# Group 0 of each attention by chunks of 512 tokens: loads, maxima and placing of a fused transformer kernel

## The chip, the cores and the metric

The kernel runs on one core of one Trainium2 chip. The metric is the device time in microseconds of one launch; three runs of the kernel before took 2192.34 us in the median (2191.07 to 2195.93).

## The reference

A stack of blocks works on x of 2 x 1024 x 256 (float32), one row of the batch at a time: attention A (16 heads of 16, projections with low-rank additions, rotary positions), a gated network with weights from a table, attention B (32 heads of 8 with a forget gate), the same network, attention C (16 heads of 16, with biases), a ternary network, a scan, and the ternary network again. What the change touches is the attention:

```python
Q, K, V = ...                     # (b, heads, s, d); A rotates Q and K
scores = einsum('bhqd,bhkd->bhqk', Q, K) * scale
# B alone: scores += c[:, :, :, None] - c[:, :, None, :],
#          c = cumsum(log_sigmoid(x @ Wf.T + bf)) along the tokens
scores = where(causal, scores, -inf)
out = einsum('bhqk,bhkd->bhqd', softmax(scores), V)
```

## The kernel before

Each engine has its own queue of instructions, written out by hand, with semaphores between them. For each row of the batch three segments `attention_segment` run (attA, attB, attC), then `last_segment`. An attention first projects: eight jobs (`JOBS`, 512 tokens each) of Q or K. Group 0 needs the first four: Q and K of chunk 0 (tokens 0 to 511), then of chunk 1. Each job's result is split into three bfloat16 parts (`cast_hi` and `cast_mid` on ScalarE, `first_rest` and `last_rest` on VectorE), stored to DRAM (`store`, L1055), and later loaded in another layout (`load(g)`, L1066 and L1068, nine DMAs), in which the contraction over parts and head channels fills up to 99 partitions. Three buffers `pt` hold the parts of a job, so `cast_hi(n)` waits for the store of job n - 3. All of these DMAs are issued by SyncE in one queue. `load(0)` waits until the first four jobs are stored and stands in front of the stores of jobs 4 to 7.

Heads are worked on in groups of four (4 groups in A and C, 8 in B). Each group has two passes. Pass 1 (`pass1`, L1167, and `maxima`, L1375) computes the scores in 38 blocks of up to 512 columns, each reduced by VectorE to row maxima (`PASS1`: 27 blocks over keys 0 to 511, of which the first 11 are for queries 0 to 511, then 11 over keys 512 to 1023). `minus_max` negates the maxima and splits them in three parts, `turn_max` (TensorE, L1227) transposes them, `keep_max` (VectorE, L1396) copies them, and `place` (SyncE, L1089) brings them as three further rows of `aug_q` in the arena. Pass 2 (`pass2`, L1187, and the exponentials on ScalarE, L1354) computes the scores transposed and with the maxima already subtracted, in 12 steps `PASS2`: four for chunk 0, eight for chunk 1. `values` (L1206) multiplies with V, `turn_out` and `normalise` end a chunk.

The order of the work around the change is written out by hand: `ORDER` mixes jobs and value tiles (`token_values`, L1253) and ends with all 38 maxima of group 0, the last two value tiles among them. Then group 0's maxima are turned and placed, with 6 maxima of group 1 (`EARLY`) beside that. In the loop `DEAL` puts the other maxima of group g + 1 (and the first six of g + 2) at four places of each step of group g. Up to the loop the blocks use six PSUM banks (`p1_bank`), in it two; pass 2 uses four. In B `gate_logs` (ScalarE) and `gate_sums` (VectorE, L1449 to L1462) compute c; it is stored in three parts behind `load(0)` (L1073) and read back (L1075) as three rows of `aug_k`. In C VectorE adds the bias of V (`biased_values`, L1441).

Of the kernel before, what the change touches and what calls it, by code (L numbers as in the profile page):

```python
# [21 lines left out]
BF16 = mybir.dt.bfloat16  # L22
I32 = mybir.dt.int32
ACT = mybir.ActivationFunctionType
# [67 lines left out]
def build(nc, io, out, upto=99):  # L92
    old = []
    with ExitStack() as ctx:
# [19 lines left out]
        nm = sb("nm", [P, GH, TILES])  # L114
        nres = sb("nres", [P, GH, TILES])
        mparts = sb("mparts", [P, 3, GH, TILES], BF16)
        mT = sb("mT", [P, 2, P], BF16)
# [5 lines left out]
        bf = sb("bf", [32, 1])  # L123
        bqk = sb("bqk", [P, 2, KD])
# [60 lines left out]
        aug_q = arena_q[:].bitcast(BF16).rearrange("p (s h t) -> p s h t", s=SLOTS, h=GH)  # L185
        aug_k = arena_k[:].bitcast(BF16).rearrange("p (s h t) -> p s h t", s=SLOTS, h=GH)
# [9 lines left out]
        parts_d = nc.dram_tensor("parts_scratch", [2, KD, 3, P, SEQ], BF16, kind="Internal").ap()  # L196
        cparts_d = nc.dram_tensor("gates_scratch", [3, 32, SEQ], BF16, kind="Internal").ap()
# [55 lines left out]
        def prologue():  # L253
            with Phase(nc, old) as ph:
# [65 lines left out]
                def _(pool):  # L320

                    pool.memset(idx[:, KD * 2 * INTER + (IT - 1) * DIM:NL], 0).then_inc(idx_clear, 1)
                    pool.memset(onesf[:], 1.0)
                    pool.memset(row_no[:], 0.0).then_inc(idx_clear, 1)
# [14 lines left out]
                def _(dve):  # L339
# [57 lines left out]
                    dve.wait_ge(ld_small, 16 * N_SMALL)  # L397
                    lo.dve_mask(dve)
# [560 lines left out]
        DEAL = [[[] for _ in range(4)] for _ in PASS2]  # L959
        EARLY = 0  # L960
        for b in range(len(PASS1)):
            due = (b + 1) / len(PASS1) - AHEAD
            ahead = 1 if due > 0 else 2
            EARLY += ahead == 2
            at = min(i for i, e in enumerate(ends) if e > due + ahead - 1 - 1e-9)
            DEAL[at // 4][at % 4].append((ahead, b))
        last = max(i for i in range(4 * len(PASS2)) if (1, len(PASS1) - 1) in DEAL[i // 4][i % 4])
        TURN_MAX = last + TURN_LAG

# [6 lines left out]
        for n in range(1, len(JOBS) + 1):  # L976
# [7 lines left out]
            ORDER += {4: [("v", 0)], 5: [("v", 1), ("v", 2)], 6: [("v", 3)], 7: [("v", 4)], 8: [("v", 5)]}.get(n, [])  # L984
        rest = [("v", 6), ("v", 7)]
        for b in range(len(PASS1)):
            ORDER.append(("max", b))
            if b % 3 == 2 and rest:
                ORDER.append(rest.pop(0))
# [729 lines left out]
```

## Time and profile before

| | us |
|---|---|
| median of three runs | 2192.34 |
| the profiled execution | 2190.88 |
| its span | 2189.2 |
| TensorE busy (matmuls) | 1881.5 (86%) |
| VectorE busy | 1467.1 (67%) |
| ScalarE busy | 1058.1 (48%) |
| mean of the granted TensorE clock | 0.915 |
| the 1216 reductions to maxima (L1375) | 749.8 |
| the 768 exponentials (L1354) | 587.4 |

The busy shares are means over stages with different limits. The rows below therefore follow one attention (A of row 0 of the batch, 129 to 323 us of the span) in order of time, with B (from 395 us) and C (from 798 us) where they differ. Row 1 of the batch repeats the three from 1165 us on.

### The profile page before, as it was taken

The numbers are of one execution on the slowest core, as the hardware profiler recorded it, in microseconds if no ns is written. First come the engines' busy times: TensorE is split into PE (matmuls) and PEld (weight loads), VectorE is DVE, ScalarE is ACT, GpSimd is POOL, SyncE is SP. The second block draws the span as 40 slices with busy tenths as digits, with TensorE's granted clock in tenths as the row PEclk, the third lists the DMA queues.
The fourth block names the chain that finished last, engine by engine and source line by source line (L and its number), as shares of the span: only waits on it lengthen the run. The fifth ranks groups of instructions, "written<-read, shape, count | busy, mean of one in ns | idle before, by whom it ended". The sixth has DMA issues, their size and how long they took to land. (4 is left out here: it accounts for less than half of the span.)

```text
span 2189.2 us, 31568 instructions
## 1 busy us (share of the span) xinstructions
PE 1881.5 (86%) x11664; PEld 1031.1 (47%) x11664; DVE 1467.1 (67%) x3002; ACT 1058.1 (48%) x1825; POOL 159.0 (7%) x137
## 2 busy tenths in 40 slices
PE   7677999789999897997776899978999988799777
PEld 5533437434444563436462343743444466343556
DVE  6768836478885457848766783547888545783876
ACT  5333563425666441565343256342566644256534
POOL 0310000000000000004131000000000000000413
PEclk9778999969999997998988799996999999699898
DMA  6037000331110116100013600043110012700001
GB/s 208 26 71 123 3 7 36 89 75 30 18 17 2 41 43 118 17 1 1 6 43 90 107 2 19 23 89 75 32 17 17 2 41 50 120 8 1 0 9 41
DMA packets 48994, 94.17 MB, mean 43 GB/s; under 512 B 9864, under 2 KB 42296, under 8 KB 43384
## 3 DMA queue, kind: packets, MB, share of 16 engines
q1 hardware_dynamic: 48832, 92.07, 19.5%
q8 instruction: 95, 1.56, 0.3%
q14 instruction: 67, 0.55, 0.1%
HBM read 67.70 MB, written 23.56 MB: 42 GB/s over the span
## 5 line engine op out<-in xcount | busy, mean ns | idle before, releaser
L1375 DVE TENSOR_REDUCE mx<-ps 128x1 f32<-128x512 f32 (+3 forms) x1216 | 749.8, 660 | 164.1 <-PE ps L1171 102.1
L1354 ACT ACTIVATE probs<-ps 128x1024 f32<-128x1024 f32 (+3 forms) x768 | 587.4, 810 | 348.6 <-PE ps L1190 247.4
L1167 PE MATMUL ps<-arena_k,arena_q 83*128 83x512 bf16 (+7 forms) x1536 | 477.0, 361 | 68.1 <-DMA arena_k<-parts_scratch 27.9
L1187 PE MATMUL ps<-arena_q,arena_k 99*128 99x512 bf16 (+7 forms) x1536 | 401.7, 331 | 14.9 <-ACT probs L1354 7.4
L1167 PEld LDWEIGHTS ps<-arena_k,arena_q 96*128 96x128 bf16 (+1 forms) x1536 | 140.9, 104 | 434.1 <-DVE mx L1375 312.7
L1206 PE MATMUL ps<-probs,v_aug 128*9 128x512 f32 (+7 forms) x3072 | 322.3, 492 | 0.0
L1187 PEld LDWEIGHTS ps<-arena_q,arena_k 99*128 99x128 bf16 (+1 forms) x1536 | 149.8, 99 | 143.4 <-ACT probs L1354 57.1
L1190 PE MATMUL ps<-masks,idb 128*128 128x128 bf16 x1024 | 202.8, 223 | 0.0
L1171 PE MATMUL ps<-masks,idb 128*128 128x128 bf16 (+2 forms) x704 | 190.4, 270 | 0.0
L672 ACT ACTIVATE sd<-var 128x1 f32<-128x1 f32 x144 | 29.2, 203 | 229.0 <-DVE var L625 229.0
L1405 DVE RECIPROCAL rec<-ps 128x16 f32<-128x16 f32 x64 | 16.1, 251 | 158.0 <-PE ps L1217 158.0
L1190 PEld LDWEIGHTS ps<-masks,idb 128*128 128x128 bf16 x1024 | 102.1, 100 | 10.9 <-issue 0.6
L473 PE MATMUL ps<-hits,diag 128*128 128x512 f32 (+1 forms) x288 | 74.0, 419 | 29.6 <-DVE hits L388 24.6
L1206 PEld LDWEIGHTS ps<-probs,v_aug 128*17 128x17 f32 (+1 forms) x3072 | 48.7, 92 | 96.3 <-issue 68.3
L1354 ACT ACT_TABLE_LOAD x6 | 7.7, 1283 | 167.8 <-PE ps L1190 167.8
L1110 POOL MEMSET v_aug<- 128x128 f32 (+1 forms) x6 | 2.4, 399 | 1165.0 <-POOLq L88 1146.4
L812 PE MATMUL ps<-x_hi,w1T 128*128 128x512 f32 x128 | 62.9, 491 | 24.9 <-DVE attn_tok L852 10.6
L580 PE MATMUL ps<-idf,xn 128*128 128x128 f32 x256 | 53.5, 297 | 33.7 <-DVE xn L633 25.1
L763 DVE TENSOR_TENSOR attn_tok<-ps,attn_tok 128x512 f32<-128x512 f32 (+1 forms) x48 | 33.1, 690 | 72.7 <-ACT attn_tok L752 72.7
L741 PE MATMUL ps<-lx_hi,wL_hi 128*128 128x512 f32 (+1 forms) x192 | 77.6, 404 | 3.9 <-ACT lx_hi L678 3.9
L1171 PEld LDWEIGHTS ps<-masks,idb 128*128 128x128 bf16 x704 | 75.9, 108 | 8.7 <-issue 1.4
L1431 DVE TENSOR_TENSOR u_sb<-probs,attn_tok 128x512 f32<-128x512 f32 x36 | 24.8, 690 | 82.2 <-ACT attn_tok L1299 82.0
(179 smaller groups left out, 2933.8 us busy)
## 6 DMA issues: line engine op xcount, KB each, us to landing
parts_scratch<-attn_tok SPq DMA_DIRECT2D x36, 384.0 KB, 3.1
arena_q<-parts_scratch SPq DMA_DIRECT2D x96, 128.0 KB, 7.3
wL_lo<-wlo_scratch SPq DMA_DIRECT2D x4, 2144.0 KB, 7.8
arena_k<-parts_scratch SPq DMA_DIRECT2D x16, 384.0 KB, 6.8
arena_q<-parts_scratch SPq DMA_DIRECT2D x96, 64.0 KB
parts_scratch<-un SPq DMA_DIRECT2D x12, 384.0 KB, 3.0
arena_k<-parts_scratch SPq DMA_DIRECT2D x16, 256.0 KB, 8.6
arena_k<-parts_scratch SPq DMA_DIRECT2D x32, 128.0 KB, 9.7
```

What stands on the lines that cost most here:

```text
L473: mm = pe.matmul(ps[:, 3 * part + b, 0:m], diag[:, q % 4, part, :], hits[:, q % 3, b * CHUNK:b * CHUNK + m], start=(v == 0), stop=(v == LU ...
L580: tr = pe.transpose(ps[:, 4 + t % 2, at:at + P], src[:, t % 3, k * P:(k + 1) * P], idf[:])
L741: mm = pe.matmul(ps[0:r, bank(n) + g, :], gate_up(wp)[:, k, g * INTER + i * P:g * INTER + i * P + r], xp[:, k, tok], start=(at == 0), stop ...
L763: dve.tensor_tensor(h_ring[0:r, n % 4, :], ps[0:r, bank(n) + 1, :], h_ring[0:r, n % 4, :], ALU.mult).then_inc(h_ready, 1)
L812: mm = pe.matmul(ps[:, bank(n), :], w1T[:, k, m * P:(m + 1) * P], xp[:, k, c * CHUNK:(c + 1) * CHUNK], start=(i == 0), stop=(i == len(part ...
L1167: mm = pe.matmul(bank[:, h, :], aug_q[0:rows1, s, h0 + h, t * P:(t + 1) * P], aug_k[0:rows1, s, h0 + h, half * CHUNK:half * CHUNK + n], st ...
L1171: mm = pe.matmul(bank[:, :, n - P:n], idb[:], mask_q.unsqueeze(1).to_broadcast([P, per, P]), start=False, stop=True, skip_group_check=True)
L1187: mm = pe.matmul(ps[:, bank, 0:N], aug_k[0:rows2, s, h, j * P:(j + 1) * P], aug_q[0:rows2, s, h, q0:q0 + N], start=True, stop=(j < 4 * c))
L1190: mm = pe.matmul(ps[:, bank, 0:P], idb[:], mask_k, start=False, stop=True)
L1206: mm = pe.matmul(ps[32 * h:32 * h + M, ACC, q0 - c * CHUNK:CHUNK], vh[:, j, g * GH + h, :], probs[:, 2 * (step % 2) + h // 2, h % 2, 0:N], ...
L1354: act.activation(probs[:, i % 4, :, 0:N], ps[:, b:b + 2, 0:N], ACT.Exp, scale=scale).then_inc(exp_done, 1)
L1375: dve.tensor_reduce(mx[:, g % 2, half, t, h0:h0 + per], ps[:, p1_bank(i), 0:per * n].rearrange("p (h n) -> p h n", h=per), AX, ALU.max).th ...
```

## The change

- `load(0)` is cut in two. Its half for chunk 0 goes out behind the stores of jobs 0 and 1, its half for chunk 1 behind those of jobs 2 and 3. The arenas and the scratch in DRAM are laid out by chunk for that, so each row of a load is two pieces of 4 KB instead of one of 8 KB.
- The first 11 maxima of group 0 are put between jobs 5 to 8 of `ORDER`, three at a time. All value tiles come before the end of the projections. The blocks use two banks throughout.
- Chunk 0's maxima of group 0 are turned and placed by themselves (`turn_max(0, 0)`, third buffer of `mT`), with 7 maxima of chunk 1 beside it. Then the first four steps of group 0 run, with its other 20 maxima at their 16 places. Before the fifth step come the six early maxima of group 1 and chunk 1's turning and placing; the other maxima of group 1 go beside the eight steps of chunk 1. Groups from 1 on keep their order.
- SyncE issues loads 1 and 2 between the two placings of group 0, load 3 behind them. The waits for all projections move from the third maximum to the first score of pass 2.
- B: the gates are stored (two DMAs) and read back before the second half of load(0), the first block of scores waits for them as before; one minimum, one multiplication and two casts leave VectorE, and ScalarE does three operations more. C: the bias of V is added by a matmul of one row, and ScalarE copies V.

```diff
@@ the order
+        FIRST_C = sum(1 for half, n, h0, per, t, masked in PASS1 if half == 0 and t < 4)
-            ORDER += {4: [("v", 0)], 5: [("v", 1), ("v", 2)], 6: [("v", 3)], 7: [("v", 4)], 8: [("v", 5)]}.get(n, [])
-        rest = [("v", 6), ("v", 7)]
-        for b in range(len(PASS1)):
-            ORDER.append(("max", b))
-            if b % 3 == 2 and rest:
-                ORDER.append(rest.pop(0))
-        START = len(PASS1) + EARLY
-        p1_bank = lambda i: i % 6 if i < START else (i - START) % 2
+            ORDER += {3: [("v", 0)], 4: [("v", 1), ("v", 2)], 5: [("v", 3)], 6: [("v", 4), ("v", 5)], 7: [("v", 6), ("v", 7)]}.get(n, [])
+            if n >= 5:
+                ORDER += [("max", 3 * (n - 5) + i) for i in range(3) if 3 * (n - 5) + i < FIRST_C]
+        ORDER += [("max", b) for b in range(3 * (len(JOBS) - 4), FIRST_C)]
+        WHILE_TURNED, WHILE_PLACED = 2, 7
+        p1_bank = lambda i: i % 2
...
@@ deal(first): the table of group 0
+                    due, ahead = begin + (1 - begin) * due, 1
...
+            if first:
+                rest = range(FIRST_C + WHILE_PLACED, len(PASS1))
+                for n, b in enumerate(rest):
+                    at = 16 * n // len(rest)
+                    table[at // 4][at % 4].append((0, b))
@@ SyncE
-                for n in range(FIRST):
-                    store(n)
-                wait_stored(sp, FIRST)
-                load(0)
+                store(0)
+                store(1)
+                wait_stored(sp, 2)
+                load(0, 0)
+                store(2)
+                store(3)
+                wait_stored(sp, 4)
+                if gates:
+                    sp.wait_ge(gdve, 3)
...
+                    sp.wait_ge(gstored, 32)
+                    load_gates(0)
+                load(0, 1)
                 for n in range(FIRST, len(JOBS)):
                     store(n)
+                sp.wait_ge(mT_first, 1)
+                sp.dma_start(aug_q[m_row:m_row + 3, 0, 0], mT[0:48, 2, :]).then_inc(placed_first, 16)
                 load(1)
-                place(0)
                 wait_stored(sp, len(JOBS))
-                for g in range(2, SLOTS):
-                    load(g)
+                load(2)
+                sp.wait_ge(mT_ready, 1)
+                sp.dma_start(aug_q[m_row:m_row + 3, 0, 1], mT[0:48, 0, :]).then_inc(placed[0], 16)
+                load(3)
@@ TensorE, pass2
+                    if g == 0 and k == 0 and pair == 0:
+                        pe.wait_ge(placed_first, 16)
...
+                    if k == (0 if g else 4) and pair == 0:
+                        pe.wait_ge(placed[g % 2], placed_by(g))
@@ TensorE, the loop
-                turn_max(0)
-                for b in range(EARLY):
-                    pass1(1, b)
-                pe.wait_ge(p1_max, START)
+                for b in range(FIRST_C, FIRST_C + WHILE_TURNED):
+                    pass1(0, b)
+                turn_max(0, 0)
+                for b in range(FIRST_C + WHILE_TURNED, FIRST_C + WHILE_PLACED):
+                    pass1(0, b)
                 for g in range(groups):
+                    table, turn_at = DEALS[min(g, 1)]
                     for k in range(len(PASS2)):
+                        if g == 0 and k == 4:
+                            for b in range(EARLY):
+                                pass1(1, b)
+                                if b == WHILE_TURNED - 1:
+                                    turn_max(0, 1)
```

## Rows read from the trace of the kernel before

**Rows 1.** Busy time by stretch: length, PE, PEld, DVE, ACT, POOL, clock, DMA share, GB/s
```profile
167.42:172.63 5.21, 3.59 (x16) 2.68 (x17) 1.31 (x3) 1.53 (x3) 0.00 (x0) 0.67 0.75 228
```

**Rows 2.** Waits: engine, line, waited for, us in total, times, longest
```profile
PE ps L1167 <- DMA arena_k<-parts_scratch: 27.9, 4, 9.6
PE ps L1167 <- DMA arena_k<-gates_scratch: 18.7, 2, 9.7
```

**Rows 3.** Timeline, the queue of SyncE, and TensorE's first block of B (start, us)
```profile
144.32 4.01 SPq L1055 DMA_DIRECT2D parts_scratch<-attn_tok  x2
156.16 1.25 SPq L1066 DMA_DIRECT2D arena_q<-parts_scratch  x3
169.04 0.61 PE L1167 MATMUL ps<-arena_k,arena_q 96*128 96x128 bf16 x4 [4.89 <-DMA arena_k<-parts_scratch]
196.82 0.90 SPq L1089 DMA_DIRECT2D arena_q<-mT  x1
424.30 0.36 SPq L1055 DMA_DIRECT2D parts_scratch<-attn_tok  x1
429.92 0.32 SPq L1073 DMA_DIRECT2D gates_scratch<-arena_k  x1
439.97 0.29 PE L1167 MATMUL ps<-arena_k,arena_q 83*128 83x128 bf16 x1 [8.93 <-DMA arena_k<-gates_scratch]
804.51 3.13 SPq L1055 DMA_DIRECT2D parts_scratch<-attn_tok  x2
```

**Rows 4.** Busy time by stretch, while load(0) of A runs
```profile
160.00:162.00 2.00, 2.00 (x7) 1.11 (x6) 1.06 (x2) 1.30 (x3) 0.12 (x1) 1.00 0.98 139
```

**Rows 5.** Timeline, VectorE's maxima of group 0: A, B, and the ninth to eleventh of C
```profile
172.63 21.74 DVE L1375 TENSOR_REDUCE mx<-ps 128x4 f32<-128x512 f32 x38
443.59 21.74 DVE L1375 TENSOR_REDUCE mx<-ps 128x4 f32<-128x512 f32 x38
837.44 2.95 DVE L1375 TENSOR_REDUCE mx<-ps 128x1 f32<-128x384 f32 x5
```

**Rows 6.** Timeline, ScalarE's exponentials: A, B of row 0, A of row 1
```profile
202.94 3.46 ACT L1354 ACTIVATE probs<-ps 128x1024 f32<-128x1024 f32 x4
211.10 1.94 ACT L1354 ACTIVATE probs<-ps 128x1024 f32<-128x1024 f32 x2 [0.93 <-PE ps L1187]
233.75 1.94 ACT L1354 ACTIVATE probs<-ps 128x1024 f32<-128x1024 f32 x2 [1.01 <-PE ps L1190]
262.24 1.08 ACT L1354 ACTIVATE probs<-ps 128x512 f32<-128x512 f32 x2 [1.92 <-PE ps L1190]
296.71 1.94 ACT L1354 ACTIVATE probs<-ps 128x1024 f32<-128x1024 f32 x2 [1.17 <-PE ps L1190]
317.10 1.09 ACT L1354 ACTIVATE probs<-ps 128x512 f32<-128x512 f32 x2 [0.48 <-PE ps L1190]
474.45 1.94 ACT L1354 ACTIVATE probs<-ps 128x1024 f32<-128x1024 f32 x2
486.30 1.94 ACT L1354 ACTIVATE probs<-ps 128x1024 f32<-128x1024 f32 x2 [0.92 <-PE ps L1187]
1238.79 1.94 ACT L1354 ACTIVATE probs<-ps 128x1024 f32<-128x1024 f32 x2
1249.19 1.94 ACT L1354 ACTIVATE probs<-ps 128x1024 f32<-128x1024 f32 x2 [0.93 <-PE ps L1187]
```

**Rows 7.** Timeline, one projection job of A: projection, rotation, values, rotated sum
```profile
158.83 1.88 PE L1127 MATMUL ps<-xnT,wA 128*128 128x512 f32 x4
160.55 1.02 PE L1244 MATMUL ps<-probs,rot 128*128 128x512 f32 x2
161.41 1.03 PE L1253 MATMUL ps<-wA,xnT 128*128 128x256 f32 x4
162.34 1.65 DVE L1424 TENSOR_TENSOR probs<-probs 128x512 f32<-128x512 f32 x1
```

**Rows 8.** Timeline, the first score of pass 2 in A
```profile
200.84 0.39 PE L1187 MATMUL ps<-arena_q,arena_k 99*128 99x512 bf16 x1 [0.99 <-DVE mx L1375]
```

More of the change, by code:

```diff
@@ L123, in build @@
         bf = sb("bf", [32, 1])
+        nbf = sb("nbf", [32, 1])
+        ones_row = sb("ones_row", [1, P])
         bqk = sb("bqk", [P, 2, KD])
@@ L1218, in turn_out, with turn_max @@
                     tr.then_inc(turned, 1)
-                def turn_max(g):
-                    pe.wait_ge(mp_ready, g + 1)
-                    if g == 0:
+                def turn_max(g, c=None):
+                    first = g == 0 and c == 0
+                    pe.wait_ge(mp_ready, 1 if first else g + 2)
+                    if first:
                         pe.wait_ge(v_kept, TILES)
@@ L1226, in turn_max @@
                     n_misc[0] += 1
-                    pe.transpose(psb(MISC, 96, P), mparts[:].rearrange("p r h t -> p (r h t)"), idb[:]).then_inc(turned, 1)
+                    rows = 96 if g else 48
+                    pe.transpose(psb(MISC, rows, P), mparts[:, 0:rows], idb[:]).then_inc(turned, 1)
                 def gate_scores():
@@ L1253, in token_values @@
                         mm = pe.matmul(ps[:, V + t % 2, 0:DIM], xnT[:, k, t * P:(t + 1) * P], w[:, 2, k, :],
-                                       start=(k == 0), stop=(k == KD - 1))
+                                       start=(k == 0), stop=(k == KD - 1 and not bias))
+                    if bias:
+                        mm = pe.matmul(ps[:, V + t % 2, 0:DIM], ones_row[:], bv[0:1, :], start=False, stop=True)
                     mm.then_inc(v_ready, 1)
@@ L1279, in pe @@
                                 values(*prev)
-                            for ahead, b in DEAL[k][place]:
+                            for ahead, b in table[k][place]:
                                 if g + ahead < groups:
                                     pass1(g + ahead, b)
-                            if 4 * k + place == TURN_MAX and g + 1 < groups:
+                            if 4 * k + place == turn_at and g + 1 < groups:
                                 turn_max(g + 1)
@@ L1330, in act @@
                             gate_logs()
-                    elif what == "v" and not bias:
+                        if n == 1 and gates:
+                            gate_hi()
+                        if n == 2 and gates:
+                            gate_mid()
+                    elif what == "v":
                         keep_values(n)
@@ L1470, in dve @@
                         last_rest(n)
+                        if n == 0 and gates:
+                            gate_scan()
+                        if n == 1 and gates:
+                            gate_rest()
                         if n == 2 and gates:
-                            gate_sums()
-                    elif what == "v" and bias:
-                        biased_values(n)
+                            gate_last()
                     elif what == "max":
@@ L1490, in dve @@
                                     if b == len(PASS1) - 1:
-                                        minus_max(g + ahead)
-                            if 4 * k + place == TURN_MAX and g + 1 < groups:
+                                        minus_max(g + ahead, None if g + ahead else 1)
+                            if 4 * k + place == turn_at and g + 1 < groups:
                                 keep_max(g + 1)
```

210 lines of the change are left out of this document (114 added, 96 removed).

## The prediction

> **What bounds the kernel now.** The change touches the start of each of the six attentions (A, B and C, for two rows of the batch), so I read that stretch of A, row 0, first by engine and stage, then the queue that feeds it, then the loop behind it. At the end of the projections VectorE works 1.31 of 5.21 us and otherwise waits [rows 1]. Then come the 38 maxima of group 0, 21.74 us in which VectorE never rests (0.572 us each), then turning and placing them, from 194.37 to the first score of pass 2 at 200.84 [rows 5, 8]. Only then does the first exponential run, at 202.94 [rows 6]. TensorE's waits for arena loads, all of them in front of the first maximum, sum to 27.9 + 18.7 = 46.6 us over the six attentions [rows 2]. In the steady loop it is TensorE that bounds: group 1 takes 262.24 - 233.75 = 28.49 us to its eleventh step with 35 maxima beside it, the last group, with none, 317.10 - 296.71 = 20.39 us. So a maximum costs the loop 8.10 / 35 = 0.23 us, against 0.572 us when it stands alone [rows 5, 6].
>
> This is the point of the whole sum: 27 maxima that now stand alone go into the loop or into a wait, at 0.23 us; against that, the loop starts its second half only after a second turning and placing. I set the time from the eleventh maximum of group 0 (M11) to the first exponential of group 1 against the same stretch after, and apart from it the time at which M11 is reached.
>
> **The loads in front.** Before, load(0) is issued at 156.16, and TensorE starts at 169.04 (the first maximum follows at 172.63): 12.9 us, of which 1536 KB at 139 GB/s, with the engines full, are 11.3 and 1.6 are start and landing [rows 3, 4, 5]. Half a load is then 1.6 + 5.65 = 7.25 us. The second store of A goes out at 144.32 + 4.01 - 0.36 = 147.97; a store lands about 2.6 us later, so the first half can go out at 150.6 and lands at 157.85. In C the second store goes out at 804.51 + 3.13 - 0.36 = 807.28; the same steps (2.9 us) give 817.5 [rows 3]. From both sides: a row of 4 KB could take as long as one of 8 KB (12.9 us, a rival below), or the halves could be a little quicker since less is queued behind; I take the bytes, because the share of 0.98 says that the engines are filled by them.
>
> The Trainium skill speaks against this: "DMA: Bandwidth & Descriptors", section Bandwidth, says that transfers under 64 KB are dominated by their descriptors, and the copies of Q fall from 128 to 64 KB here, in B from 64 to 32. By its fit (2.0 us and the bytes over 436 GB/s, measured on another path) a half would save 0.15 us of 2.3. The trace disagrees so far as it can: it moves 139 GB/s with the engines full, far below that fit's rate, so something else limits it. No run here shows the halves yet.
>
> **M11, attention A.** Before: 172.63 + 11 x 0.572 = 178.9 [rows 5]. After, TensorE has in one queue: projection of job n (1.88), rotation of n-1 (1.02), values, three score blocks of the maxima; the third of them waits for the first maximum, as there are two banks now. VectorE has: rotated sum (two operations, 0.69 each, one drawn out to 1.65 when GpSimd works beside it), a rest, another rest after ScalarE's cast, three maxima [rows 7]. The two queues wait for each other in a ring: 2.35 + 0.7 + 0.9 + one maximum 0.6 + block 0.4 + projection 1.9 + rotation 1.1 = 7.9 us a job. It starts with the landing: blocks and job 6's projection end at 161.6, rotation 162.6, then one round of 7.9 and one of 6.0, which has no projection: the last rotated sum starts at 176.6, and it, the last rests, a cast and two maxima take 5.5: M11 at 182. So A loses 3.1 us: the maxima are not free under the projections there. Bounds: -3.9 (all of the 5.21 - 1.31 idle us of before is filled [rows 1]) to +6 (GpSimd draws out more operations).
>
> **M11, attention C.** No rotation, so the ring is looser. From 817.5 TensorE has 9 blocks and more (4), two projections (3.8), four tiles of values at 1.03 each, and each now with a one-row matmul for the bias, bounded by zero and by the whole of a tile's 1.03, taken 0.45 [rows 7]: 5.9. VectorE gives up the eight additions of the bias, ScalarE takes eight copies in its idle time. With VectorE's last rests and two maxima behind TensorE's queue (about 5.6) M11 is at 836.8, against 837.44 + 2.95 = 840.4 [rows 5]: 3.6 us won. Bounds 0 to -8.
>
> **M11, attention B.** Before, store of the gates 429.92, first block 439.97, M11 443.59 + 11 x 0.572 = 449.9 [rows 2, 3, 5]: 10 us, since the gates' store is queued behind load(0). After, they follow the fourth store (before at 424.30 [rows 3], now some 2.6 us earlier as four VectorE operations on 32 x 1024 elements leave it for ScalarE and TensorE's wait for them goes), land, are read back, and only then may the first block run, at about 430.3, for it waits for the gate rows too. Behind that block in TensorE's queue stand two projections, four tiles of values and all further maxima; nothing else can pass. M11 comes at 448 at full clock, at 452 if the clock falls in the wait. I take no change, with -2 and +2 as bounds.
>
> **From M11 to group 1.** Before, A: 233.75 - 178.9 = 54.8 us [rows 5, 6]. After, step by step:
> - clearing the bank and five small operations 1.6, two maxima 1.2 (the turning lies beside them), copy 0.2, then the placing DMA, whose cost I take from before: 196.82 to the first score of pass 2 at 200.84, 4.05 with the copy's end [rows 3, 8]: 7.05. Five maxima lie in that wait at no cost; VectorE needs 3 of the 4 us for them.
> - to the first exponential 202.94 - 200.84 = 2.1 (its table load is there before and after).
> - four steps with 20 maxima where 11 were: 211.10 - 202.94 = 8.16, plus 9 x 0.23 = 10.2; VectorE alone 20 x 0.572 = 11.4 from 1.1 us before: 10.3 [rows 5, 6].
> - second turning: 1.3 for six operations, two of group 1's maxima 1.2, copy 0.2, placing 4.05, first exponential 0.8: 7.55. Before nothing of it was there. Four more maxima hide in it.
> - eight steps with 38 maxima where 27 were: 233.75 - 211.10 = 22.65, plus 11 x 0.23 = 25.2; VectorE 38 x 0.572 + 2 = 23.7, just under [rows 6].
>
> Sum 52.2. In A and C 2.0 more: load(1) and load(2), 3 MB, now go out right behind the first placing, from M11 + 4.05 on, and need 1.6 + 22.6 us: the queue is free at M11 + 28.2. The second placing would land at M11 + 7.05 + 2.1 + 10.3 + 2.7 + 4.05 = M11 + 26.2 alone. In B the loads are half as large. So A 54.2 - 54.8 = -0.6, C the same, B 52.2 - 54.8 = -2.6 (B's own start was slower before, see the clock).
>
> Tile layout, the third buffer for the turned maxima, negating bf once in the prologue (0.2 us or less) and one more small turning are in the steps above or under 1 us in all. The steady groups keep their order.
>
> **The clock.** The granted clock falls to half where TensorE idles. The first four steps take 8.16 us in A, 10.40 in A of row 1 (1249.19 - 1238.79), 11.85 in B (486.30 - 474.45) [rows 6]: a start at 1.2 GHz costs up to 3.7. Such a start stays possible after M11, and a second one comes with the second placing, in which TensorE has six blocks in 5.5 us. I take the first as before and 1.0 us an attention for the second, between nothing and 3.7.
>
> **Sum.** A +3.1 - 0.6 = +2.5; B -2.6; C -3.6 - 0.6 = -4.2; together -4.3, two rows of the batch -8.6, clock +6.0: -2.6 us. The profiled execution took 2190.88 us (span 2189.2), which gives 2188.3; it lies 1.46 under the median of 2192.34, so 2189.7: what is moved pays for its second placing and for little more.
>
> **Rivals.**
> 1. *The clock falls in both waits* and the change is slower. Place: the scores behind each placing. If every attention starts at half clock twice, the first costs 22.2 us instead of the some 10 of before (B's 3.7 and three of 2.2 as in A of row 1), the second 22.2: -8.6 + 12 + 22 = +25, 2218 us. It decides from 8.6 / 6 = 1.4 us an attention on. For it: B of row 0. Against: TensorE has more to do in the new waits than before.
> 2. *A half load takes as long as a whole one.* The first block comes 5.65 us later in all six, and TensorE's queue with it: +34 - 3, about 2223. Against it is the engines' share; this is the skill's rule as a mechanism of this kernel.
> 3. *The waits for the loads are filled.* The rings don't bind, the maxima run wholly in the 46.6 us that TensorE waits now: -46.6, with the -0.6, -2.6, -0.6 of the second part twice and the clock +6: 2192.3 - 46.6 - 7.6 + 6 = 2144; if two thirds are filled, 2160. For it: VectorE has nearly 4 us of idle time a piece there, ScalarE more. Against: both queues run in order, and the first block stands in front of two projections.
> 4. *The idle time only moves.* The early steps don't run earlier in effect, what the loads give back is lost in the second placing: 2192.
>
> **Chances.** My sum 0.40 (2174 to 2201: 0.17 faster, 0.17 same, 0.06 slower), rival 1 0.20, rival 2 0.07, rival 3 0.20, rival 4 0.13 (0.03, 0.08, 0.02). Faster 0.40, same 0.25, slower 0.35, at 0.2% or 4.4 us, about what a measurement of this kernel can tell from no change. The range 2155 to 2220 reaches to rival 1 and to the nearer part of rival 3 and leaves out about 0.2; my sum's own range is 2174 to 2201.
>
> **What would show it.** Right: first block of A 7 to 8 us behind the first half's issue; VectorE waiting for rotations in A (2 us a job); first exponential some 12 us earlier in A and 18 in C, the fifth step's first exponential 18 us behind it, not 8; 25 us from there to group 1; TensorE idle for some 4 us before the fifth step. Wrong: a half load near 12 us; VectorE full between the first block and M11; clock at half through the first steps in all six; eight steps that take 28 us since VectorE bounds them (3 us an attention, +18 in all).

## The result and the profile after

The changed kernel is slower. It took 2232.49 us in the median of four runs (2227.95 to 2242.67), where the kernel before took 2194.14 beside it: a ratio of 1.0181, 95% interval 1.016 to 1.0203. The forecast was 2189.7 with a range up to 2220. The profiled execution of after took 2242.67 (span 2241.0) and is the longest of its four, 10.2 us above the median; before's took 2190.88. The stretches below are from these two, so they add up to some 50 us instead of 38. From the page of the kernel after:

```profile
span 2241.0 us, 31820 instructions
PE 1911.4 (85%) x11702; PEld 1025.8 (46%) x11702; DVE 1467.6 (65%) x3041; ACT 1072.2 (48%) x1847; POOL 159.0 (7%) x138
L1428 DVE TENSOR_REDUCE mx<-ps 128x1 f32<-128x512 f32 (+3 forms) x1216 | 759.6, 659 | 236.7 <-PE ps L1196 146.3
L1407 ACT ACTIVATE probs<-ps 128x1024 f32<-128x1024 f32 (+3 forms) x768 | 590.3, 809 | 497.5 <-PE ps L1220 308.0
```

VectorE is as busy as before (1467.6 us against 1467.1). TensorE's busy time grew by 29.9 us and ScalarE's by 14.1, where the span grew by 51.8: work stands further apart. Where, a table of stretches tells. "Start" is the load of ScalarE's table for the layer norm ahead of an attention, X0 the first exponential of group 0, X4 that of its fifth step, G1 that of group 1, all read from ScalarE's timeline; each number is the sum over the six attentions of one profiled execution, in us.

| kernel | start to X0 | X0 to X4 | X4 to G1 | G1 to end |
|---|---|---|---|---|
| before | 543.8 | 59.2 | 135.8 | 792.7 |
| after | 436.7 | 132.7 | 213.1 | 798.1 |

107.1 us are won ahead of the first exponential, as the early steps promise; 73.5 are given back in the four early steps and the wait behind them, 77.3 in the eight steps of chunk 1, 5.4 later. The front of A, row 0, on its timelines (SyncE's queue, TensorE, VectorE), which answer to [rows 3, 5]:

```profile
144.17 4.01 SPq L1073 DMA_DIRECT2D parts_scratch<-attn_tok  x2
150.38 1.25 SPq L1086 DMA_DIRECT2D arena_q<-parts_scratch  x3
157.33 0.40 PE L1192 MATMUL ps<-arena_k,arena_q 96*128 96x128 bf16 x4 [3.15 <-DMA arena_k<-parts_scratch]
163.50 0.69 DVE L1479 TENSOR_TENSOR probs<-ps,cs 128x512 f32<-128x512 f32 x1 [3.22 <-PE ps L1276]
166.44 1.60 DVE L1428 TENSOR_REDUCE mx<-ps 128x1 f32<-128x384 f32 x3
167.29 1.93 PE L1155 MATMUL ps<-xnT,wA 128*128 128x512 f32 x4
170.12 0.69 DVE L1479 TENSOR_TENSOR probs<-ps,cs 128x512 f32<-128x512 f32 x1 [2.07 <-PE ps L1276]
179.17 1.28 DVE L1428 TENSOR_REDUCE mx<-ps 128x1 f32<-128x512 f32 x2
```

The half load serves its first block 6.95 us after it is issued, where the whole took 12.9. Then VectorE waits for each rotation, and the eleventh maximum (M11) ends at 180.45. The stretch behind it, on ScalarE's timeline, with the placings of SyncE and the last maxima of group 0 on VectorE between them; it answers to [rows 6, 8]:

```profile
183.31 0.90 SPq L1124 DMA_DIRECT2D arena_q<-mT  x1
188.88 1.94 ACT L1407 ACTIVATE probs<-ps 128x1024 f32<-128x1024 f32 x2
203.18 1.29 DVE L1428 TENSOR_REDUCE mx<-ps 128x1 f32<-128x512 f32 x2 [0.23 <-PE ps L1196]
207.07 0.75 SPq L1129 DMA_DIRECT2D arena_q<-mT  x1
209.85 1.03 PE L1217 MATMUL ps<-arena_q,arena_k 99*128 99x512 bf16 x2 [0.85 <-DMA arena_q<-mT]
210.92 1.02 ACT L1407 ACTIVATE probs<-ps 128x1024 f32<-128x1024 f32 x1 [8.64 <-PE ps L1217]
242.97 0.39 PE L1217 MATMUL ps<-arena_q,arena_k 99*128 99x512 bf16 x1 [1.29 <-DMA arena_q<-mT]
243.73 1.94 ACT L1407 ACTIVATE probs<-ps 128x1024 f32<-128x1024 f32 x2 [2.47 <-PE ps L1220]
```

The 20 maxima beside the first four steps are done at 204.47, 15.6 us after X0; the wait behind them takes 6.4, the eight steps 32.8. Busy time by stretch of the kernel after, columns as in [rows 1]: A's four steps; C's four steps, its wait, its eight steps; three stretches of B's eight steps:

```profile
188.88:204.50 15.62, 14.33 (x90) 5.46 (x87) 11.50 (x19) 5.52 (x8) 0.00 (x0) 0.76 1.05 139
864.96:878.02 13.06, 11.42 (x90) 4.82 (x87) 11.28 (x20) 5.52 (x8) 0.00 (x0) 0.99 1.05 138
878.02:886.91 8.89, 3.52 (x17) 1.30 (x17) 4.54 (x13) 0.00 (x0) 0.00 (x0) 0.74 1.06 141
886.91:922.17 35.26, 30.47 (x191) 11.45 (x190) 25.45 (x48) 14.00 (x17) 0.00 (x0) 0.87 0.25 34
494.70:499.00 4.30, 4.30 (x15) 0.66 (x13) 1.98 (x3) 2.05 (x2) 0.00 (x0) 0.50 0.23 34
503.00:507.00 4.00, 4.00 (x15) 0.67 (x14) 1.91 (x4) 1.40 (x2) 0.00 (x0) 0.52 0.00 0
515.00:519.00 4.00, 3.57 (x31) 1.59 (x29) 3.46 (x6) 1.53 (x2) 0.00 (x0) 1.00 0.00 0
```

Two things are to be seen. At a granted clock of half, TensorE is full (4.30 of 4.30) and VectorE half idle. At full clock neither is full (3.57 and 3.46 of 4.00 in B, 11.42 and 11.28 of 13.06 in C), and yet C's four steps take 13.06 us to their last maximum, where those of the kernel before took 8.16 to the next step [rows 6] and 8.42 to their last maximum. The theories with which I went to the chip: **ring**, the two PSUM banks make a block on TensorE and its maximum on VectorE wait for each other, alone and between the scores; **clock**, TensorE at 1.2 GHz behind the waits; **VectorE**, the density of maxima alone; and for the front, that something in the values or the gates costs.

### The profile page after: what moved, and what is told of

Same layout as the page of the kernel before. It is cut to its first block and busy times, and to the rows that moved or that the text cites. A ratio compares the mean times of both kernels' runs of the same rounds, so it can differ in the third digit from the quotient of the medians.

```text
span 2241.0 us, 31820 instructions
## 1 busy us (share of the span) xinstructions
PE 1911.4 (85%) x11702; PEld 1025.8 (46%) x11702; DVE 1467.6 (65%) x3041; ACT 1072.2 (48%) x1847; POOL 159.0 (7%) x138
## 5 line engine op out<-in xcount | busy, mean ns | idle before, releaser
L1428 DVE TENSOR_REDUCE mx<-ps 128x1 f32<-128x512 f32 (+3 forms) x1216 | 759.6, 659 | 236.7 <-PE ps L1196 146.3
L1192 PE MATMUL ps<-arena_k,arena_q 83*128 83x512 bf16 (+7 forms) x1536 | 469.2, 355 | 98.3 <-DVE mx L1428 67.5
L1217 PE MATMUL ps<-arena_q,arena_k 99*128 99x512 bf16 (+7 forms) x1536 | 416.4, 341 | 29.2 <-DMA arena_q<-mT 21.6
L1192 PEld LDWEIGHTS ps<-arena_k,arena_q 96*128 96x128 bf16 (+1 forms) x1536 | 133.0, 100 | 477.1 <-DVE mx L1428 354.6
L1236 PE MATMUL ps<-probs,v_aug 128*9 128x512 f32 (+7 forms) x3072 | 330.0, 503 | 0.0
L1196 PE MATMUL ps<-masks,idb 128*128 128x128 bf16 (+2 forms) x704 | 178.5, 254 | 0.0
L676 ACT ACTIVATE sd<-var 128x1 f32<-128x1 f32 x144 | 29.2, 203 | 224.7 <-DVE var L629 224.7
L1220 PEld LDWEIGHTS ps<-masks,idb 128*128 128x128 bf16 x1024 | 102.8, 100 | 13.7 <-issue 4.9
L816 PE MATMUL ps<-x_hi,w1T 128*128 128x512 f32 x128 | 63.9, 499 | 25.0 <-DVE attn_tok L856 10.6
L767 DVE TENSOR_TENSOR attn_tok<-ps,attn_tok 128x512 f32<-128x512 f32 (+1 forms) x48 | 33.1, 690 | 77.3 <-ACT attn_tok L756 77.3
L477 PEld LDWEIGHTS ps<-hits,diag 128*128 128x128 f32 x288 | 57.5, 212 | 45.6 <-ACT diag L416 22.2
L745 PE MATMUL ps<-lx_lo,wL_hi 128*128 128x512 f32 (+1 forms) x192 | 78.3, 408 | 0.0
L745 PE MATMUL ps<-lx_hi,wL_lo 128*128 128x512 f32 (+1 forms) x192 | 78.0, 406 | 0.0
```

What stands on the lines that cost most here:

```text
L477: mm = pe.matmul(ps[:, 3 * part + b, 0:m], diag[:, q % 4, part, :], hits[:, q % 3, b * CHUNK:b * CHUNK + m], start=(v == 0), stop=(v == LU ...
L745: mm = pe.matmul(ps[0:r, bank(n) + g, :], gate_up(wp)[:, k, g * INTER + i * P:g * INTER + i * P + r], xp[:, k, tok], start=(at == 0), stop ...
L767: dve.tensor_tensor(h_ring[0:r, n % 4, :], ps[0:r, bank(n) + 1, :], h_ring[0:r, n % 4, :], ALU.mult).then_inc(h_ready, 1)
L816: mm = pe.matmul(ps[:, bank(n), :], w1T[:, k, m * P:(m + 1) * P], xp[:, k, c * CHUNK:(c + 1) * CHUNK], start=(i == 0), stop=(i == len(part ...
L1192: mm = pe.matmul(bank[:, h, :], aug_q[0:rows1, s, t // 4, h0 + h, t % 4 * P:(t % 4 + 1) * P], aug_k[0:rows1, s, half, h0 + h, 0:n], start= ...
L1196: mm = pe.matmul(bank[:, :, n - P:n], idb[:], mask_q.unsqueeze(1).to_broadcast([P, per, P]), start=False, stop=True, skip_group_check=True)
```

## The experiments

All ratios are to the kernel before on the same chip. The stretches of all of them:

| kernel | median, us | ratio | start to X0 | X0 to X4 | X4 to G1 |
|---|---|---|---|---|---|
| e5 values, gates | 2191.07 | 0.998 | 535.6 | 64.3 | 136.2 |
| e8 and halves | 2169.79 | 0.9904 | 515.6 | 63.9 | 136.3 |
| e6 and interleaved maxima | 2188.31 | 0.9977 | 540.8 | 61.9 | 136.5 |
| e1 and two banks | 2212.65 | 1.0082 | 561.7 | 58.0 | 136.4 |
| after: and early steps | 2232.49 | 1.0181 | 436.7 | 132.7 | 213.1 |
| e7 before, two banks | 2245.12 | 1.0233 | 588.8 | 64.0 | 135.8 |
| e10 after, not interleaved | 2220.43 | 1.013 | 426.2 | 130.5 | 208.6 |
| e3 after, 17 alone | 2238.29 | 1.0198 | 437.1 | 169.2 | 172.3 |
| e4 after, filler | 2231.84 | 1.0174 | 449.1 | 123.1 | 198.3 |
| e9 after, half-width maxima | 2219.95 | 1.0122 | 439.6 | 130.5 | 196.9 |
| e11 after, turned sooner | 2236.95 | 1.0201 | 434.5 | 131.4 | 216.2 |
| e12 e8, two maxima in a gap | 2161.05 | 0.9859 | 511.0 | 60.3 | 136.2 |

The first five rows are a ladder: each kernel is the one above it with one more part of the change. By the medians its steps are -21.3, +18.5, +24.3 and +19.8 us. Two of them hold more than their name says. e8 also has B's gates stored ahead of the second half of load(0), as in the change. And in e6 the first eleven blocks take turns in two banks, where in e8 all have six.

**The early steps taken back: e1.** Group 0 is turned once, the loop is the old one, the banks stay two.

```diff
...
-                for b in range(FIRST_C, FIRST_C + WHILE_TURNED):
+                for b in range(FIRST_C, len(PASS1)):
                     pass1(0, b)
-                turn_max(0, 0)
-                for b in range(FIRST_C + WHILE_TURNED, FIRST_C + WHILE_PLACED):
-                    pass1(0, b)
+                turn_max(0)
+                for b in range(EARLY):
+                    pass1(1, b)
...
```

> Halves of load(0), 11 maxima, values, gates and bias under the projections as in the changed kernel, but group 0 is turned and placed once, after all its 38 maxima, and the loop is that of before. Ring and clock theories alike: the loss is in the part behind the eleventh maximum, which is that of before here, so only the earlier eleventh maximum is left (-1.9, +0.4 in A, -3.6, -4.3 in B, -2.8, -1.1 in C read from the two traces, together about -9.5): 2184 us. Rival: the loss comes from loads and projections (maxima among the jobs, smaller DMAs): time stays at 2225 to 2235.

2212.65 us, 1.0082 [1.0052, 1.0111]: 20 us better than after, but not the 2184 that the front alone should have given. The 27 maxima behind the projections took 180.03 to 199.37, 0.716 us each. Their timelines in e1 (first and last group of them on VectorE, three pairs of blocks on TensorE between):

```profile
180.03 10.98 DVE L1418 TENSOR_REDUCE mx<-ps 128x1 f32<-128x512 f32 x16
195.81 3.56 DVE L1418 TENSOR_REDUCE mx<-ps 128x1 f32<-128x384 f32 x5 [0.24 <-PE ps L1194]
184.90 1.21 PE L1190 MATMUL ps<-arena_k,arena_q 96*128 96x512 bf16 x2 [0.19 <-DVE mx L1418]
186.29 1.21 PE L1190 MATMUL ps<-arena_k,arena_q 96*128 96x512 bf16 x2 [0.19 <-DVE mx L1418]
187.69 1.21 PE L1190 MATMUL ps<-arena_k,arena_q 96*128 96x512 bf16 x2 [0.19 <-DVE mx L1418]
```

A pair every 1.39 to 1.40 us, and TensorE waits for VectorE's release of a bank ahead of each: a ring of two.

**The banks: e6 and e7.** e6 is e1 with six banks again for the blocks behind the projections; e7 is the kernel before with two.

```diff
@@ e7, the kernel before
-        p1_bank = lambda i: i % 6 if i < START else (i - START) % 2
+        p1_bank = lambda i: i % 2
...
```

> The kernel of e1_old_loop (first load in halves, eleven maxima and the values under the projections, group 0 turned once and placed whole), and the 27 blocks that follow the projections and the 6 of group 1 take turns in six PSUM banks again instead of two. Theory (two banks make TensorE and VectorE take turns, 0.73 us a maximum where six banks give 0.57): 27 x 0.16 = 4.3 us less in each attention from the last block's memset to the first exponential (28.26 to about 24.0), 26 us over the six, so 2212.65 to about 2187, a few us under the kernel before. Rival (the blocks were slow since TensorE was granted half its clock there, whatever the banks): stays above 2205.

> The kernel before with one line changed: the blocks of the first 44 maxima take turns in two PSUM banks instead of six. Theory (price of the two banks): 38 maxima at 0.70 to 0.73 instead of 0.57 to 0.60, so 5 to 6 us in each attention, 30 to 36 over the six: 2224 to 2230. Rival (banks cost nothing as long as two blocks are in flight): within 10 of 2194.

e6: 2188.31 us, 0.9977 [0.9961, 0.9992]. The same 27 maxima in one run, on VectorE in e6, and 21 of the 38 of A in e7:

```profile
181.62 15.63 DVE L1424 TENSOR_REDUCE mx<-ps 128x1 f32<-128x512 f32 x27
```

```profile
178.49 14.17 DVE L1375 TENSOR_REDUCE mx<-ps 128x1 f32<-128x384 f32 x21 [1.42 <-PE ps L1171]
```

15.63 / 27 = 0.579 us with six banks against 0.716 with two; e1 and e6 differ by 24.3 us, 4 an attention, for the banks alone. e7: 2245.12 us, 1.0233 [1.0211, 1.0255], 52.9 us slower than before, more than the 30 to 36 expected: in e7 the first maxima, which have value tiles among them, are held up too (the 38 maxima took 171.46 to 200.81, 29.35 us where [rows 5] has 21.74), and none of its six attentions has the four steps at 8.16 us, as two of the kernel before have, but 10.2 to 11.7. **Ring** is shown for maxima that stand alone: two banks cost more than the whole change does.

**Values and gates: e5.** The kernel before with the value tiles under the projections, the gates' operations on ScalarE and C's bias by a matmul.

```diff
...
-            ORDER += {4: [("v", 0)], 5: [("v", 1), ("v", 2)], 6: [("v", 3)], 7: [("v", 4)], 8: [("v", 5)]}.get(n, [])
-        rest = [("v", 6), ("v", 7)]
+            ORDER += {3: [("v", 0)], 4: [("v", 1), ("v", 2)], 5: [("v", 3)], 6: [("v", 4), ("v", 5)], 7: [("v", 6), ("v", 7)]}.get(n, [])
+        rest = []
...
```

> The kernel before with the values all under the projections, the gates' steps on ScalarE and the bias of V by a matmul; loads, maxima and placing as before. By the two traces B's projections end some 2.6 us earlier and C's VectorE has 3.4 us less to do, part of it in a wait: -2 to -8, 2188 to 2192 us. If this part is to blame for the loss: above 2200.

2191.07 us, 0.998 [0.9963, 0.9998]: not to blame, at best a small gain.

**Halves without the maxima among the projections: e8, e10.** e8 has the halves of the load, all 38 maxima behind the projections, six banks and the old loop. e10 is the changed kernel with the edit shown, and keeps two banks.

```diff
-            if n >= 5:
-                ORDER += [("max", 3 * (n - 5) + i) for i in range(3) if 3 * (n - 5) + i < FIRST_C]
-        ORDER += [("max", b) for b in range(3 * (len(JOBS) - 4), FIRST_C)]
+        ORDER += [("max", b) for b in range(FIRST_C)]
```

> The load of group 0 in two halves and the values under the projections, but all 38 maxima behind the projections, in six banks, and group 0 placed whole, the loop as before. Against e6 it takes away only the eleven maxima among the projections. Theory (the maxima among the projections are worth what VectorE's and TensorE's waits for the rotations hold there): 10 to 25 us above e6, so 2197 to 2212. Rival (they only push the projections back by as much): within 5 of e6.

> The changed kernel with the eleven first-half maxima of group 0 behind the projections instead of among them; all else, two banks too, as changed. Theory (among the projections a maximum costs more than behind them: in e8 the last projection ended 6 to 10 us earlier and the eleventh maximum 2 to 5 us earlier than in e6): the eleven take 11 x 0.73 = 8.0 us behind projections that end 6 to 10 us sooner, so the eleventh ends about 3 us sooner in the two kinds of attention with rotations and with gates, and at about the same time in the third; 4 x 3 = 12, so 2232 to about 2220. Rival (the projections' end is set by something else): within 4 of 2232.

e8: 2169.79 us, 0.9904 [0.9872, 0.9935]. Both of its theories fall: it is 18.5 us below e6, not above it. Run again it was 2170.66, 0.9902 [0.9882, 0.9921].

> The kernel of e8_halves_only again, beside e12 and with more rounds, since it is the fastest so far and the difference to e12 is small: 2168 to 2172, 0.987 to 0.993 of the kernel before.

e10: 2220.43, 1.013 [1.0111, 1.0149], 12 us below after, as the theory built on e8 said. From the timelines of e8 in A (the last projection on TensorE, the first eleven maxima on VectorE):

```profile
160.25 1.88 PE L1152 MATMUL ps<-xnT,wA 128*128 128x512 f32 x4
170.77 6.13 DVE L1422 TENSOR_REDUCE mx<-ps 128x4 f32<-128x512 f32 x11
```

Counted from the start of the attention (118.13 here, 116.96 in after), the last projection ends at 44.0 in e8 and at 52.3 in after. The maxima put in among the projections held these up by 8.3 us (10.3 in B and 6.0 in C, same reading). The banks don't do that: in e10, with two, the last projection of A ends at 44.1. Behind the projections, in one run, all eleven take 6.13, and M11 is reached at 58.8 instead of 63.5. Of the 18.5 us between e8 and e6 not all is the order of the work, since e6's eleven have two banks; e10 against after, with two banks in both, gives 12.1. The halves of the load are worth about what e8 has over e5, 0.8%. Half of the 20.0 us from start to X0 lies in B's two attentions, and there the gates' earlier store is in it.

**Two maxima in a gap: e12.** e8 with two of the eleven between the last job's two rests, where VectorE waits for ScalarE's cast.

```diff
+            if n == len(JOBS):
+                ORDER += [("max", 0), ("max", 1)]
             if n == FIRST or n == len(JOBS):
                 ORDER.append(("rem2", n - 1))
```

> The kernel of e8_halves_only with two of the eleven maxima placed in VectorE's one clear gap near the end of the projections: between the last job's first rest and its second, where VectorE waits for ScalarE's cast (0.69 us in A), behind the last rotation on TensorE's queue. Theory (a maximum among the projections is free only where it falls in a wait that no queue in front of it shares): about 0.6 us less in each attention, so 2169.8 to about 2166. Rival (any maximum among the projections costs as those of the changed kernel did, about 0.7 us an attention more than it saves for each two): 2171 to 2175.

2161.05 us, 0.9859 [0.9841, 0.9877]: the fastest of all, 31 us under the kernel before beside it. VectorE in A, in e8 and then in e12:

```profile
168.77 0.69 DVE L1487 TENSOR_TENSOR u_sb<-probs,attn_tok 128x512 f32<-128x512 f32 x1
170.16 0.69 DVE L1491 TENSOR_TENSOR attn_tok<-u_sb,attn_tok 128x512 bf16<-128x512 f32 x1 [0.69 <-ACT attn_tok L1337]
```

```profile
168.10 0.69 DVE L1489 TENSOR_TENSOR u_sb<-probs,attn_tok 128x512 f32<-128x512 f32 x1
168.71 1.28 DVE L1424 TENSOR_REDUCE mx<-ps 128x4 f32<-128x512 f32 x2
169.91 0.68 DVE L1493 TENSOR_TENSOR attn_tok<-u_sb,attn_tok 128x512 bf16<-128x512 f32 x1
170.51 4.94 DVE L1424 TENSOR_REDUCE mx<-ps 128x2 f32<-128x512 f32 x9
```

The gap is filled: the two maxima, 1.14 us of work when they stand alone, bring M11 forward by 0.58 us. Start to X0 falls by 4.6 us over the six, 0.8 an attention; 3.6 more lie in X0 to X4 (10.65 in e8 and 8.16 in e12 in A, row 0), where kernels with the old loop differ from one attention to the next with the clock at the start (8.16 to 11.85 in before, [rows 6]). So of the 8.7 us between the medians (9.6 against e8 run again beside it) about half is the edit's own, as expected, and half I can't claim for it.

**The price in the loop: e3, e4, e9.** e3 lets 17 maxima of group 1 instead of 6 stand alone ahead of the fifth step. e4 fills both waits with matmuls that nothing reads. In e9 the maxima beside group 0's steps read every second score in A and C, so their running maximum differs slightly from the true one.

```diff
@@ e3
-                            for b in range(EARLY):
+                            for b in range(EARLY_FIRST):
                                 pass1(1, b)
...
@@ e4, with pe.wait_ge(exp_done, 7) ahead of the second wait
+                                filler(1)
...
@@ e9
-                                      ps[:, p1_bank(i), 0:per * n].rearrange("p (h n) -> p h n", h=per), AX, ALU.max)
+                                      ps[:, p1_bank(i), 0:per * n].rearrange("p (h n) -> p h n", h=per)[:, :, 0:n:part], AX, ALU.max)
```

> The changed kernel, with 17 instead of 6 maxima of group 1 alone before the fifth step of group 0, so 27 instead of 38 beside the eight steps of chunk 1. Ring theory (a maximum beyond four a step costs 0.9 us since score blocks alternate over two banks, in order with scores and values, and VectorE runs dry meanwhile): eight steps fall from 32.8 to 38.2 us to about 23 to 26, the second wait grows by 11 x 0.572 less 1 of idle time = 5.3: -4 to -7 an attention, 2232 - 33 = 2199 us. Clock theory (the second wait's half clock makes the steps slow): the wait is longer and TensorE as idle in it, so the steps stay slow at their start; the eight steps keep 5 us or more above 22.65 and the time stays within 10 us of 2232.

> The changed kernel with matmuls of no use (99 rows, 512 columns, into a bank that the next score overwrites) between and behind the maxima in both waits, to keep TensorE at work there. Clock theory: granted clock 1.0 in the first steps behind each wait, eight steps of A, B, C near 31 us instead of 33, 38, 35, four steps 1 to 2 us shorter: -4 an attention, 2208 us. Ring theory: where the clock was full already (A from its second step on) nothing changes; a clock of 1.0 wins only in B and C, together 10 to 15 us at most, 2220 us. Neither: 2232, or more if the filler delays the maxima.

> The changed kernel, where in four of the six attentions (not the two with gates) the maxima dealt into the twelve steps of the first group read only every second key's score, so that VectorE's part of each is about halved (0.57 to about 0.3 us) while TensorE's blocks stay as they are; the running maximum is then a slightly different number. 58 maxima an attention. Theory (block and reduction take turns in two banks between the scores and values, so the reduction's time is on the path): at least half of the 0.28 us saved shows, 8 us in each attention, 33 over the four, 2232 to about 2200; if VectorE alone set the pace 16 us each, 2168. Rival (TensorE at half clock, or the order of the blocks on its queue, sets the pace): within 8 of 2232.

e3: 2238.29 us, 1.0198 [1.017, 1.0225]. The eight steps fell by 40.8 us over the six attentions and the stretch ahead of them grew by 36.5: eleven maxima cost as much alone as in the steps, and nothing is gained. The ring's 2199 fell; what the clock theory said of this run held, with eight steps of 28.0 to 29.2 us. e4: 2231.84 us, 1.0174 [1.0143, 1.0204], as after. The filler did lift the clock (mean 0.932 against 0.918), and the eight steps fell by 14.8 us (in A they grew, by 1.9 and 2.8) and the four with their wait by 9.6, but start to X0 grew by 12.4, since the last of the filler stands ahead of the first score. e9: 2219.95 us, 1.0122 [1.0105, 1.014], 12.5 us below after where the ring wanted 33 and VectorE alone 64. Busy time by stretch: in e3 the first 4.6 us of A's eight steps, at half clock; in e4 C's eight steps, and in A the end of the second wait and what follows; in e9 C's eight steps:

```profile
219.39:224.00 4.61, 4.61 (x18) 1.37 (x17) 2.51 (x4) 3.42 (x4) 0.00 (x0) 0.50 0.50 78
```

```profile
886.83:918.71 31.88, 26.86 (x191) 10.55 (x190) 25.20 (x48) 13.68 (x18) 0.00 (x0) 1.00 0.29 39
204.00:210.44 6.44, 4.15 (x20) 1.64 (x21) 3.35 (x7) 0.00 (x0) 0.00 (x0) 0.91 1.00 137
210.44:216.00 5.56, 5.31 (x24) 1.79 (x22) 3.74 (x6) 2.65 (x3) 0.00 (x0) 0.50 1.02 145
```

```profile
879.46:912.15 32.69, 30.90 (x191) 11.75 (x190) 16.79 (x48) 14.00 (x17) 0.00 (x0) 0.83 0.27 36
```

In e9 VectorE works 16.79 us in these steps where it worked 25.45, so 8.7 us are freed for 38 maxima. Over A and C the eight steps fall by 2.6 us an attention, the four steps and the wait by nothing (88.4 to 88.1 over four attentions). And B, which e9 does not touch, gained 2.9 an attention as well. In these sums the first steps run mostly at half clock, where TensorE is full and a shorter maximum wins little (C's fifth step takes 5.53 us in e9, 5.80 in after). At one clock the last six of C's eight steps compare; before (A), after and e9, with 19, 26 and 26 maxima:

```profile
216.84:233.75 16.91, 16.68 (x139) 7.39 (x138) 13.55 (x29) 9.10 (x12) 0.00 (x0) 1.00 0.17 29
898.77:922.17 23.40, 19.44 (x146) 7.90 (x145) 17.61 (x36) 9.31 (x12) 0.00 (x0) 1.00 0.01 3
891.49:912.15 20.66, 18.96 (x146) 8.07 (x145) 11.36 (x35) 9.31 (x12) 0.00 (x0) 1.00 0.01 4
```

There e9 frees 6.25 us of VectorE, and 2.74 of them come out of the 6.49 us that after has more than before; the other 3.75 stay, with TensorE busy 18.96 of 20.66. So **VectorE** alone is not the bound, though the prediction had named it as what eight steps of 28 us would show. Nor is **clock** alone: with the clock at 1.00 from end to end e4's eight steps take 31.88, where [rows 6] has 22.65 with eleven maxima fewer. What TensorE waits for in them, in the kernel before (A, with its busy time) and in e4 (C):

```profile
211.10:233.75 22.65, 22.30 (x175) 9.44 (x174) 18.68 (x37) 13.47 (x17) 0.00 (x0) 1.00 0.38 56
PE ps L1167 <- DVE mx L1375: 0.2, 1, 0.2
PE ps L1192 <- DVE mx L1439: 2.8, 8, 0.6
PE ps L1217 <- DMA arena_q<-mT: 1.3, 1, 1.3
PE ps L1263 <- DVE mparts L1461: 0.6, 1, 0.6
```

The kernel before has TensorE full and waits once, for 0.2 us. In e4 TensorE is 4.6 us longer busy and waits 2.8 us in eight pieces for VectorE to release a bank, with the scores and values of pass 2 in the same queue behind the block that waits, and 1.9 us for the turning and placing of group 1. So the turns in two banks are seen in the loop too, as one part of its price. What more banks would give there was not tried: pass 2 holds four, the values and the turnings one each, and no run gave the loop more.

**The turning of group 1: e11.** Two places sooner.

```diff
-            return table, last + TURN_LAG
+            return table, last + (1 if first else TURN_LAG)
```

> The changed kernel with the turning of group 1's maxima two places sooner (place 39 instead of 41 of group 0's 48). Theory (in the changed kernel the first score of group 1 waits 0.8 to 1.4 us for the placing in each attention): the wait goes, 1.0 x 6, so 2232 to about 2226. Rival (TensorE then waits at place 39 for VectorE's last maxima and their splitting as long as it waited for the placing): within 3 of 2232.

2236.95 us, 1.0201 [1.0183, 1.0218]: no gain, and 2 us beyond the rival's band, whose mechanism is there. TensorE's waits, in after and then in e11:

```profile
PE ps L1217 <- DMA arena_q<-mT: 21.6, 19, 4.3
PE ps L1259 <- DVE mparts L1450: 17.4, 24, 1.1
```

```profile
PE ps L1259 <- DVE mparts L1450: 22.4, 24, 1.5
PE ps L1217 <- DMA arena_q<-mT: 10.6, 12, 3.9
```

11.0 us of waiting for the placing go, 5.0 come back as waiting for VectorE, and of the other 6 the time shows nothing. By the exponentials of C, row 0, the last two of the twelve steps fall from 5.90 to 3.67 us (3.56 in the kernel before) and the tenth grows from 4.56 to 6.29, all at full clock; in B of row 0 the granted clock falls to 0.50 in the eleventh step, behind TensorE's new wait.

## Why the prediction was wrong

The forecast was missed by 42.8 us. Between the profiled executions it is 54: 2188.3 forecast, 2242.67 measured. By the steps of the prediction, in us, an attention or the sum of six:

| step | forecast | measured |
|---|---|---|
| half load, issue to first block, A | 7.25 | 6.95 |
| M11, A (two rows) | +3.1 | +1.9, +0.4 |
| M11, B | 0 | -3.6, -4.3 |
| M11, C | -3.6 | -2.8, -1.1 |
| M11 to X0 | 9.15 | 8.0 to 8.4 |
| 20 maxima beside four steps, from X0: A, B, C | 10.3 | 15.6, 16.3, 13.1 |
| second wait: B | 7.55 | 5.8 |
| second wait: A, C | 9.55 | 6.1 to 6.4, 8.9 to 9.6 |
| eight steps | 25.2 | 32.8 to 38.3 |

By these rows and the stretches the 54 us come together so: 56 for the maxima in the loop at full clock (6 x 2.7 in the four steps, 6 x 6.7 in the eight, with e4's 31.88), 17.5 for the clock beyond the 6 that were forecast, and 5.4 behind the first group; against them M11 came 8.5 us sooner, X0 another 5.8, and the second waits were 10.5 us shorter.

- **The front was right.** The half load's size follows its bytes, and rival 2 falls: 6.95 us to the first block against 12.9. The rule that the prediction set against it (the Trainium skill, "DMA: Bandwidth & Descriptors", section Bandwidth: transfers under 64 KB are dominated by their descriptors) is not tested in A, whose copies are of 64 KB and more. (The prediction lets a store land in 2.6 us in A and in 2.9 in C, which changes nothing.) The ring of TensorE and VectorE in A is there, with waits of 3.22 and 2.07 us for the rotations and 6.6 us a job instead of 7.9. M11 came earlier than forecast by 8.5 us over the six. But I compared with the kernel before as a whole and never asked what the halves would be worth by themselves: e8 and e10 show that the maxima among the projections give back 12 us or more of the 21.
- **The waits for the placings were right or forecast too long.** The placing behind loads 1 and 2 waited in C, where the score came 5.25 us after the issue (880.59 to 885.84), and not in A, where it was issued later against the loads: 207.07 to 209.85, 2.78 us.
- **The failed step is "a maximum costs the loop 8.10 / 35 = 0.23 us"**, used for the twenty beside the four steps and the 38 beside the eight. It was a mean over steps with some three maxima each, in which a block hardly ever waited for a maximum: TensorE was busy 28.08 of 28.49 us in group 1 and 19.14 of 20.39 in the last group, so a maximum cost the 0.26 us that its block added to TensorE's work. At five a step each further one cost (13.06 - 8.42) / 9 = 0.52 us in C's four steps and (31.88 - 22.65) / 11 = 0.84 in e4's eight, both at full clock. 2.3 of these 9.2 us lie in the last two steps, where the maxima are as many as before, but the turning of group 1 comes three places later (place 41 instead of 38) and its placing is waited for; the other six steps give 0.63 a maximum. That is about the 0.572 of a maximum that stands alone in six banks, so nothing was won by moving them. The prediction took VectorE's sum (11.4 and 23.7 us) as the floor of the stretches and landed within 1.5 us of it. Measured, neither engine's sum was reached: VectorE was busy 25.20 and TensorE 26.86 of e4's 31.88 us.
- **Two banks had no term.** The text says that there are two banks now and uses it for one wait of TensorE. Wherever maxima stand alone, the price is 0.68 to 0.72 us instead of 0.57 to 0.58. e7 shows 52.9 us for it in the old kernel. In the new one it is smaller, as few maxima stand alone, but it takes away what early steps could win: e1 lies 24.3 us above e6, and the early steps need pass 2's four banks, and one each for values and turnings, beside the blocks, so they can't be had with six.
- **The clock** was sized at 1.0 us an attention. The four steps with their maxima took 15.6 and 16.3 us at a granted 0.76 and 0.71 in A and B against 13.06 at 0.99 in C, so 2.5 to 3.3 us. The eight steps begin at half clock with TensorE full; where the filler removed that, they got 3.4 us (C, both rows) and 6.1 to 6.6 us (B) shorter. Over the six, after's eight steps lie 21.8 us above 31.88 each, where rival 1 had 22.2 for the second start; the first start cost 11.8 us in all, against 10.2 before. So rival 1 was right for the second wait, and it came on top of the failed step.
- **The rivals.** 1 in part; 2 no; 3 no; 4 in mechanism: the 107 us won ahead of X0 only moved, but where that rival set the price of the move at nothing, it cost another 49.

The Trainium skill has the rule that I passed over: "Perfetto Trace Analysis", section Matmul Optimizations, "Ensure all 8 PSUM banks are being leveraged to maximize available instruction-level parallelism". The runs agree, with 0.579 against 0.716 us a maximum (e6, e1). Read as a rival it would have said slower from the diff's one line on banks.

## What to carry to other kernels

A marginal price read from a loop holds for the density at which it was read: before moving work into a loop, count what each engine has per step after the move, and where two engines hand over through few buffers take the sum of a round, not the larger of the two. Price a change in the number of buffers as a part of its own. Work goes cheaply into a gap with no other queue in front of it: two maxima in VectorE's one wait for a cast cost 0.56 us instead of 1.14, eleven among the projections held these up by 6 to 10 us. And split a change with several parts into a ladder: here one part, the halves of the load with the gates' earlier store, was a gain of about 0.8% hidden in a loss of 1.8%.

## What the runs showed that I had not expected

- One line on the banks of the blocks costs the kernel before 2.3% (e7), the largest effect of all.
- TensorE's granted clock fell to 0.50 at 210.44 in e4 although it had been busy 4.15 of 6.44 us in the wait, at a granted 0.91; the same filler held it at 1.00 in C. So the filler is no sure means.
- The same code of B took 38.2 and 38.3 us for its eight steps in after, and 35.3 and 35.4 in e9, which differs only in A and C, and 35.4 in e10, which differs only ahead of the loop. The stretch at half clock was shorter there. A gain of 3 us an attention in one profiled execution is no verdict on an edit.
